# Scaling softmax exponentials on GpSimd: four heads in one two-tensor multiplication, or head by head with a per-partition scalar

### What is the reference?

```python
q, k, v = (proj(Wq, bq), proj(Wk, bk), proj(Wv, bv))     # 8 heads of 32
scores = jnp.einsum('bhqd,bhkd->bhqk', q, k) * SCALE
mask = (adj_matrix + bond_matrix)[:, None, :, :]
attn = jax.nn.softmax(scores * mask, axis=-1)
ctx = jnp.einsum('bhqk,bhkd->bhqd', attn, v)
...
x = _layernorm(x + _L0_gnn_ref(...), axis=-1)
x = _layernorm(x + _L1_gnn_ref(...), axis=-1)
x = _layernorm(x + _L2_gnn_ref(...), axis=-1)
x = _layernorm(x + _L3_gnn_ref(...), axis=-1)
```

### What was edited?

`rsum` is `[128, 2, HEADS, 1]`: one value for each partition and head. Before, one instruction multiplies four heads by it, spread over the 128 columns; after, each head has an instruction of its own that takes the value as a per-partition scalar, and multiplies by 1.0 in its second operation. The signal comes with the fourth.

```diff
             def probs_half(g, half):
 
-                r, s = g % 2, slice(4 * half, 4 * half + 4)
+                r = g % 2
                 pool.wait_ge(signal(f"rsum{half}"), g + 1)
-                nc.gpsimd.tensor_tensor(probs[:, r, s], probs[:, r, s], rsum[:, r, s].to_broadcast([128, 4, N]),
-                                        ALU.mult).then_inc(signal(f"probs{half}"), 1)
+                for slot in range(4 * half, 4 * half + 4):
+                    last = nc.gpsimd.tensor_scalar(probs[:, r, slot], probs[:, r, slot], rsum[:, r, slot], 1.0, ALU.mult, ALU.mult)
+                last.then_inc(signal(f"probs{half}"), 1)
```

### What does the profiler show before the change?

How to read it: one execution, slowest core, us unless ns; L and a number is a source line. 1 busy time by engine, 2 the same in 40 slices (tenths; PEclk the granted TensorE clock), 3 DMA queues, 4 the chain that set the end, 5 groups by cost and what they waited for, 6 DMA issues and landing times.

```text
span 151.2 us, 3818 instructions; the slowest of 8 cores (149.2 to 151.2 us)
## 1 busy us (share of the span) xinstructions
PE 135.4 (90%) x1130; PEld 122.1 (81%) x1130; DVE 112.8 (75%) x453; ACT 96.9 (64%) x311; POOL 83.9 (55%) x148
## 2 busy tenths in 40 slices
PE   5679679998999899999977999999999999999840
PEld 5579569978899689998857889889998999877720
DVE  0365372339898979998999988999989878793960
ACT  3314396986999699997983975644654746246302
POOL 5330319688227682475774878626676283545561
PEclk9999999999999999999999999999999999999995
DMA  4899999300000000000000000000000000001001
GB/s 75 182 201 207 308 299 387 122 0 0 4 0 0 4 2 4 2 0 2 4 2 0 4 0 0 2 7 0 0 35 4 35 2 35 2 4 69 0 35 69
DMA packets 4183, 7.98 MB, mean 53 GB/s; under 512 B 578, under 2 KB 1986, under 8 KB 4164
## 3 DMA queue, kind: packets, MB, share of 16 engines
q1 hardware_dynamic: 4164, 7.75, 18.1%
HBM read 6.70 MB, written 1.05 MB: 51 GB/s over the span
## 4 chain that ended last, share of the span: by engine, by line
PE 33%; issue 22%; POOL 20%; DVE 12%; ACT 6%; DMA 3%; POOLq 1%; SPq 0%; DVEq 0%; ACTq 0%
PE ps L395 16%; POOL rstd L341 7%; POOL x3b L369 3%; DMA wqk_raw<-wqk_dram 3%; DVE probs L987 3%; POOL vareps L337 3%; ACT probs L768 3%; DVE x L976 3%; PE ps L440 3%; PE ps L620 2%; PE ps L451 2%; POOL rstdh L341 2%; POOL x2s L283 2%; PE ps L517 2%; PE ps L594 1%
## 5 line engine op out<-in xcount | busy, mean ns | idle before, releaser
L328 POOL TENSOR_TENSOR probs<-probs,rsum 128x512 f32<-128x512 f32 x16 | 17.2, 1074 | 21.4 <-DVE rsum L999 21.4
L768 ACT ACTIVATE probs<-probs,neg_max 128x128 f32<-128x128 f32 x64 | 24.8, 395 | 3.2 <-DVE neg_max L992 3.2
L341 POOL TENSOR_TENSOR rstd<-vareps,minus_half 128x1 f32<-128x1 f32 x32 | 18.7, 583 | 2.5
L987 DVE CUSTOM_DVE_ANT_0 probs<-ps,adj_s 128x128 f32<-128x128 f32 x64 | 14.8, 286 | 6.4 <-PE ps L440 5.3
L395 PE MATMUL ps<-x0s,wqk_s 128*128 128x256 f32 x96 | 14.8, 319 | 2.3 <-DVE wqk_s L885 2.3
L395 PEld LDWEIGHTS ps<-x0s,wqk_s 128*128 128x128 f32 x96 | 14.0, 224 | 2.6 <-issue 2.6
L337 POOL TENSOR_TENSOR vareps<-mv,eps 128x1 f32<-128x1 f32 x32 | 6.6, 205 | 15.6 <-DVE mv L971 15.4
L965 DVE BATCH_NORM_STATS2 stats<-x 128x6 f32<-128x256 f32 x32 | 13.4, 418 | 0.3
L976 DVE TENSOR_SCALAR x<-x,mv,rstd 128x256 f32<-128x256 f32 x24 | 12.8, 537 | 0.3 <-POOL rstd L341 0.2
L395 PE MATMUL ps<-w_s,hs 128*128 128x256 f32 x96 | 12.9, 285 | 0.0
L395 PE MATMUL ps<-w_s,mxs 128*128 128x512 f32 x48 | 12.4, 394 | 0.0
(11 more groups left out here) (151 smaller groups left out, 377.4 us busy)
## 6 DMA issues: line engine op xcount, KB each, us to landing
x0T<-xT_dram SPq DMA_DIRECT2D x4, 256.0 KB, 10.8
w_raw<-w_dram SPq DMA_DIRECT2D x2, 512.0 KB, 11.3
out_dram<-x SPq DMA_DIRECT2D x8, 128.0 KB, 1.9
x<-x_dram SPq DMA_DIRECT2D x1, 768.0 KB, 13.6
wqk_raw<-wqk_dram SPq DMA_DIRECT2D x2, 256.0 KB, 5.9
wvo_raw<-wvo_dram SPq DMA_DIRECT2D x2, 256.0 KB, 8.0
adjT_s<-adjT_dram SPq DMA_DIRECT2D x1, 512.0 KB, 7.8
wqk_raw<-wqk_dram SPq DMA_DIRECT2D x1, 512.0 KB, 11.2
```

The costliest lines, as they stand in the source:

```text
L328: nc.gpsimd.tensor_tensor(probs[:, r, s], probs[:, r, s], rsum[:, r, s].to_broadcast([128, 4, N]), ALU.mult).then_inc(signal(f"probs{half} ...
L341: power = nc.gpsimd.tensor_tensor(rstd[n][:, r:r + 1], vareps[n][:, r:r + 1], minus_half[:, :], ALU.pow)
L768: last = nc.scalar.activation(probs[:, r, slot, :], probs[:, r, slot, :], ACT.Exp, bias=neg_max[:, r, slot:slot + 1], accum_out=row_sum[:, ...
L987: last = nc.vector.tensor_tensor_reduce(probs[:, r, slot, :], ps[:, slot // 2, N * (slot % 2):N * (slot % 2) + N], adj_s[:, g], 1.0, LOWES ...
```

### How fast was the old version?

| | before |
|---|---|
| time, median of 3 runs | 154.62 us (153.97 to 155.17) |
| span of the profiled execution, slowest core | 151.2 us (cores 149.2 to 151.2) |
| PE busy | 135.4 us (90%) |
| DVE busy | 112.8 us (75%) |
| ACT busy | 96.9 us (64%) |
| POOL busy | 83.9 us (55%), 148 instructions |
| chain that ended last | PE 33%, issue 22%, POOL 20%, DVE 12%, ACT 6% |
| mean granted TensorE clock, cores | 0.975 to 0.988 |

### What was predicted before the run?

The prediction took TensorE and VectorE, not GpSimd, as busiest while the weights are scaled (60 to 92 us), with GpSimd's fixed order delaying rstd steps. Its sum was 154.6 + 2 + 0.5, or 157.1 us, range 154.0 to 161.0.

### What happened to the run time?

Slower: a run takes 2.1% more time than it did.

| | before | changed |
|---|---|---|
| time, median | 155.1 us (5 runs, 153.97 to 155.5) | 157.77 us (5 runs, 157.19 to 158.87) |
| ratio of the times | | 1.0206, 95% interval 1.0165 to 1.0248 |
| GpSimd busy, instructions | 83.9 us, 148 | 89.7 us, 196 |
| GpSimd scaling, all | 16, 17.2 us | 64, 23.8 us |
| GpSimd scaling, half of four heads | 1.04 us | 1.41 us |

The kernel became 2.1% slower by this ratio, or 3.2 us; the medians of the table differ by 2.7 us. In one execution of the changed kernel, the profiled one, cores 4 to 7 ran at lower granted clocks than the others, so the ratio leaves it out, and its lines are read on core 3, whose granted clock was 0.997.

What follows compares the result with a forecast made beforehand.

Steps and rivals of the forecast that it cites:

- the added GpSimd time: 64 scalings of 128x128 in place of 16 multiplications of 1.07 us: 19 us more GpSimd work in all.
- the share of it that shows: Most delay hidden behind TensorE's and VectorE's own queues; 1 to 3 us of the last four halves' lateness at the end.
- The length of one scaling: GpSimd's softmax-weight scalings: about 0.56 us for 128 elements, so a half takes some 2.26 us instead of 1.07.
- The rival: Scalings: 0.86 us row an outlier, 128 elements 0.2 us, VectorE in sooner: about 152.8 us; faster by over 1%: 0.12.
- GpSimd nearly full: From 60 to 92 us: about 9.5 us more work with 11.4 us idle, so GpSimd's queue runs late.
- Where it shows: Last four halves, from 82.9 us on: 4.8 us later against about 1.4 us of waits; 1 to 3 us at the end.
- More meetings of VectorE and GpSimd, 0 to 1 us: VectorE instructions, like the 2.45 us normalization, run beside GpSimd ones more often, though each shorter: about 0 to 1 us.

### Why was the prediction right in the time and wrong in how it comes?

The kernel took 157.77 us against 155.1 us, a ratio of 1.0206 (1.0165 to 1.0248). Forecast were 157.1 us, a range of 154.0 to 161.0, and slower by over 1% with a chance of 0.60. Direction and size came out, the size by luck: the added GpSimd time was put at three times what it was (19 us against 6.6), and the share of it that shows at a third of what it was (2 of 19 us against 2.2 of 6.6), at the wrong place. The two made up for each other.

**The main cause.** GpSimd has a fixed part of about 0.26 us in each scaling instruction of the new form. With four of 128 columns in place of one of 512, a half of the heads takes 1.41 us instead of 1.04. GpSimd is not full, but its queue is in order, and behind the scalings stand the reciprocal roots (rstd) that VectorE's next normalization needs. On a core at full clock VectorE fell 1.2 us behind by waits for them, of 0.70, 0.26 and 0.25 us. A further 0.7 us came at one collision with a GpSimd instruction of 2.35 us, and for that TensorE had first to wait 0.25 us for the late weights themselves. With the scalings as they were and 0.43 us of unrelated work behind each, so that what stands behind the scalings came late and the weights themselves did not, or hardly, the time was 1.0106 of that before, and neither this wait nor the collision came. With the four instructions only in the 8 halves directly ahead of such a root, the kernel had the whole price, 1.0207; with them only in the 8 others, none, 1.0008. With the change kept whole and three of the roots moved ahead of the scalings the ratio was 1.0043; the same move without the change was not tried, so some of this gain may be the move's own. That it is the cutting and not the form is shown by the old two-tensor form cut by head: 1.47 us for a half, and 159.2 us against 155.02.

**The length of one scaling: mis-sized.** The forecast put 0.56 us for 128 columns, between a row of 0.86 us for 256 and one of 0.27 us for a single column, and so 1.2 us more for a half and 19 us more for GpSimd. Measured were 0.39 us and 6.6 us. The row of 0.86 us multiplies by a constant, in one operation. Alone on the engine that form took 0.85 us for 256 columns, and the per-partition form 0.48 us. A row of the same operation name is not a row of the same price; the one-column row of 0.27 us, also with two operations and a per-partition scalar, was the right anchor for the fixed part. The rival, that the row was an outlier and 128 columns cost 0.2 us, was half right, but its 0.2 us lie below what even one column took.

**GpSimd nearly full: wrong.** It was busy for 22.5 of the 32 us in question, where 30 were forecast. An engine need not be full for its queue to cost time.

**Where it shows: wrong place.** The forecast put 1 to 3 us at the last four halves, behind 82.9 us, as the last of them lay on the chain of waits. From 80 us on VectorE lost only 0.2 us. The loss began 30 us earlier, where that chain ran through VectorE and TensorE and showed no GpSimd: an rstd ended at 50.57 us and its user started at 50.60. There VectorE came to wait 0.70 us. Neither a row of waits nor the chain shows a hand-over with no slack; only the two timelines side by side do.

**More meetings of VectorE and GpSimd, 0 to 1 us: right in size, with 0.7 us, and not in its reason.** It was not by more GpSimd time. VectorE, 1.6 us late, reached an instruction of 0.29 us just 0.02 us after a GpSimd split of 2.35 us had begun, and was held for 2.47 us. Before, it reached it 0.39 us ahead of the split. The split came later as well, by 1.2 us; the lead was lost because the result that this instruction reads hung on TensorE, which now waited for the scaled weights. The forecast had no term for late weights.

**Not foreseen, and not settled: the TensorE clock.** VectorE's work between its first masked scores of graph 2 and its last statistics grew by 2.2 us on a core at full clock, from 112.95 to 115.13 us, and the time by 3.2 us. Cores whose clock fell at about 80 us needed about 1.5 us more, one of them 2.8 us. They were 2 of 8 in the profiled execution before and 4 of 8 after; but these four are cores 4 to 7, whose granted clocks were 0.954 to 0.977 in that execution against 0.976 to 0.997 on the others. The kernel before, with seven instructions added behind its end and none changed ahead of it, also had 4 of 8. So the counts do not show that the change makes the clock fall more often, and the last 1 us stays unexplained.

**What stays open.** How the 2.2 us divide between late roots and late weights is read from the traces, and no run had the weights late and the roots on time with the old order. Nor is the form of a loss fixed by its cause: with the unrelated work behind each scaling, the first 0.7 us came as a collision where the changed kernel had a wait.

### What carries over to other kernels?

Cutting one GpSimd instruction into n costs n - 1 fixed parts, here about 0.24 us each in the new form (1.41 us against 0.70 for a half) and 0.14 in the old (1.47 against 1.04), so a form that is cheaper by the column (0.70 us against 1.04 for 512) still loses when it must be issued by head. Before work is added to an engine that is half idle, look at what stands behind it in its queue and at how little time lies between that result's end and its user's start, not at its busy share. And order a queue so that short results which another engine waits for go ahead of long ones that nobody needs yet: with that the changed kernel went from 1.0206 to 1.0043.

### What did the runs show of the hardware?

A GpSimd multiplication of 256 columns by a constant, in one operation, took 0.85 us; by a per-partition scalar, with a second multiplication by 1.0, it took 0.48 us. Whether the constant or the missing second operation makes the difference wasn't tried. The column prices were 0.86 ns for the per-partition form, 1.67 ns where the second tensor is one value spread over the columns (0.40 and 1.04 us for 128 and 512), and 2.1 ns for two full tensors (1.29 us for 512 and 2.38 us for 1024 in the kernel before). The Trainium skill, "GPSIMD Engine Reference", section "3.1 Elementwise — side-by-side cycle accounting", gives 1.03 cycles an element to a short body, which its read and write ports bound, and about 2.6 to `tensor_tensor` with two inputs; at 1.2 GHz that is an estimate from the page of 0.86 and 2.2 ns. These runs agree, with 0.86 and 2.1 ns. The spread operand lies between them.

VectorE also holds GpSimd: beside a VectorE subtraction of two SBUF tensors (1.00 us) a half of the scalings took 2.14 us instead of 1.41, and in the kernel before the same subtraction, there of 0.95 us, made an rstd of 0.55 us take 1.27.

TensorE's granted clock fell on some cores after it had waited for the held normalization: to 0.80 and 0.63 as means of two windows of 3 us, and to 0.50, the lower level of 1.2 GHz, in the window from 82 to 85 us on core 4 of the changed kernel. The wait was 1.62 us before, with 2 of 8 cores falling, and 2.05 us in the changed kernel, with 4 of 8. With the two-tensor form cut by head it was 2.04 us with 7 of 8, with the new form only ahead of an rstd 2.04 us with 3 of 8, with the new form elsewhere 1.62 us with 3 of 8. In the kernel before with the added instructions behind its end it was 1.62 us with 4 of 8. So the length of the wait settles neither on which cores nor on how many it falls.
